# A six-stage transformer kernel on eight cores: the FP4 feed-forward stages tile by tile, the MoE scatter in two banks, the last W2 piece in two, fewer projections ahead of the first scores

## The chip, the cores and the metric

The program runs on the 8 cores of one Trainium2 chip, with no exchange between them. Cores 2b and 2b+1 both work on batch item b (512 tokens of width 128); they repeat the first four stages and each keeps half of the 512 query rows in the last two. The metric is the device time in microseconds of the slowest core. Engines: TensorE (PE, with its weight loads PEld), VectorE (DVE), ScalarE (ACT), GpSimd (POOL), SyncE (SP, which issues the DMAs). All values are 32-bit floats, or fp32r in some matmuls of the attentions.

## The reference

Six residual stages, each on a layer norm of x:

```
x = x + 0.5 * ffn0(ln(x))     # MoE, 32 experts, each takes its 8 top tokens
x = x + attn0(ln(x))          # 16 heads of 64, rotary, log-distance bias
x = x + 0.5 * ffn0(ln(x))     # the same MoE
x = x + 0.5 * ffn1(ln(x))     # FP4 FFN, 128 -> 352 -> 128
x = x + attn1(ln(x))          # 16 heads of 8, ALiBi, causal
x = x + 0.5 * ffn1(ln(x))     # the same FP4 FFN
```

The MoE stage ends with a scatter: the experts' outputs go back to the tokens that were chosen, weighted. The FP4 FFN rounds its input, its hidden values and its weights to a 4-bit grid in blocks of 16 along the last dimension:

```
scale = max(max|x| over 16, 6e-12) / 6
q     = nearest of {0, .5, 1, 1.5, 2, 3, 4, 6} to |x|/scale, signed, * scale
gate, y = q(x) @ q(Wg).T, q(x) @ q(Wu).T ;  out = q(silu(gate) * y) @ q(Wd).T
```

## The kernel before

Each engine has its own hand-written instruction stream; the order in the stream is the order of the work, and engines meet through semaphores alone. No planner is involved. Between stages there is a barrier: each engine drains (`end_stage`, L219) and waits for the other four (`barrier`, L227; the wait is recorded at L220). DVE and ACT do the layer norm's variance before they wait (`ln_stats`, L239, `ln_act`), and PE fills the time with dummy matmuls of an identity (`keep_warm`, recorded at L270).

**First and third stage** (`moe_pe` L295, `moe_act`, `moe_dve` L432). The weights W1 and W2 come in eight 1 MB pieces each, from one SP queue, followed in the first stage by `wqkv` and `wo0`. PE does the hidden layer expert group by expert group (L300), transposes (L310), the output layer (`expert_out`, L317), and the scatter, four matmuls into bank 7 (L392). DVE adds the whole bank to x (L489), drains, and then takes the statistics of the four tiles (`bn_stats`, L241), combines them (L245), and normalises (L252). In the third stage ACT still copies the FP4 weights to SBUF (L1496) after the scatter, so that it reaches the barrier last.

**Second and fifth stage** (`att_pe` L824, `att_act`, `att_dve` L1155, `att_pool`): scores on PE, bias and row minimum on DVE (L1181), exponential on ACT (L1050), transposes on PE (L894), evacuations on ACT and DVE (L804, L802), values (L911). The fifth stage begins with eight warm-ups, four transposes, the projections of Q and K in four head groups (`proj1`, L884) and of V (L971). Five Q/K projections stand ahead of V and one behind it, then come the first two score matmuls (L853), then the last two projections. DVE and ACT split K and Q into high and low parts (L1093, L1090, L1214, L1217) and mask Q (L1224). At the end of the stage DVE picks the core's own two tiles of x (L1284, L1285) between the last output scaling (L1281) and the residual (L1289). GpSimd clears a buffer of the stage, `VS1`, at the stage's start (L1319).

**Fourth and sixth stage**, the FP4 FFN (`fp4_pe` L600, `fp4_act` L648, `fp4_dve` L668, `fp4_pool` L728): four token tiles in the fourth stage (r = 0) and two in the sixth (r = 1), always in two halves p. For each half DVE normalises, finds the block scales (L495 to L497), scales (L501), makes a rounding constant from the exponent (L502, L503), adds and subtracts it (L559, L560) and multiplies back (L562). PE transposes (L609), ACT copies (L654), PE makes gate and up (L619), ACT does silu (L656). DVE multiplies the first half's hidden values (L687) and scales them, and GpSimd rounds them (L559, L560, L567). The second half is rounded by DVE with a magnitude from ACT (L659, then L714 to L716). PE transposes the hidden values (L630), ACT copies (L663), PE multiplies by the down weights (L637), and DVE adds to x (L722), one half at a time. Warm-ups stand before the first half (22 and 14), ahead of the hidden transposes (28 and 10), and between.

## Time and profile before

| | |
|---|---|
| median of 3 runs | 320.46 us (320.39 to 341.88) |
| profiled execution, device time | 323.44 us |
| its span, slowest core (core 5) | 321.7 us |
| spans of all cores | 318.6 to 321.7 us |
| PE busy on core 5 | 283.9 us, 88% of the span |
| DVE, ACT, POOL busy | 206.4, 192.2, 71.8 us (64%, 60%, 22%) |

Core 5's stages, read from its timeline by the start of the next stage's statistics or warm-ups: first MoE to 62.8 us, first attention to about 198, second MoE to 227.5, first FP4 FFN to 252.1, second attention to 302.5, last FP4 FFN to the end. Times in rows are from the start of the core's span. A line number is that of the kernel's source; a helper's line (L270, L241) stands for all its callers. PE rows count two records for an fp32 matmul and one for a transpose; PE spans overlap a little, since the ends are modelled. In a timeline the bracket at the end is the idle time of the engine before the row and what ended it.

### The profile page before, as it was taken

The page shows a single profiled execution, that of the slowest core. Times are in us where ns is not written, and L with a number is a line of the kernel's source. Part 1 is how long each engine was busy: PE and PEld are TensorE (multiplying, and loading weights), DVE is VectorE, ACT ScalarE, POOL GpSimd, SP SyncE. Part 2 cuts the span into 40 slices and gives each one's busy share as a digit, 9 for nine tenths or more (in the row PEclk, how much of TensorE's full clock was granted, in tenths as well). Part 3 has the DMA queues.
Part 4 walks back from the last instruction along what each step waited for, and adds up shares of the span by engine and source line. Part 5 has one row for each costly group of instructions (what it writes and reads, how often), then busy time and mean ns, then how long its engine had stood idle before and what let it go on. Part 6 is the DMA issues. An engine that isn't in the chain of part 4 may idle for free.

```text
span 321.7 us, 6545 instructions; the slowest of 8 cores (318.6 to 321.7 us)
## 1 busy us (share of the span) xinstructions
PE 283.9 (88%) x2349; PEld 198.3 (62%) x2349; DVE 206.4 (64%) x622; ACT 192.2 (60%) x426; POOL 71.8 (22%) x78
## 2 busy tenths in 40 slices
PE   4846768699989999999999998999989898998875
PEld 1611336574665666666676775858869767765754
DVE  3492373248877859686754425883897468777594
ACT  4530793248797786968797764401422667999511
POOL 6000000006573443525240010000005223300012
PEclk9995558789999999999999999999999999999999
DMA  7999999800973649577599999930200000000000
GB/s 160 319 314 350 316 344 328 272 2 25 170 159 95 143 95 220 147 196 181 160 184 277 333 327 348 339 146 4 84 1 2 1 0 2 0 2 4 0 2 16
DMA packets 14614, 48.80 MB, mean 152 GB/s; under 512 B 2198, under 2 KB 4566, under 8 KB 10486
## 3 DMA queue, kind: packets, MB, share of 16 engines
q1 hardware_dynamic: 14390, 48.26, 51.9%
q8 instruction: 19, 0.31, 0.4%
q10 hardware_dynamic: 192, 0.12, 0.2%
q14 instruction: 13, 0.11, 0.1%
HBM read 37.23 MB, written 0.13 MB: 116 GB/s over the span
## 4 chain that ended last, share of the span: by engine, by line
PE 59%; DVE 13%; DMA 11%; SPq 7%; issue 4%; ACT 4%; POOL 1%; POOLq 0%; DVEq 0%; ACTq 0%
DMA W<-in_w 11%; PE PS L894 11%; PE PS L911 9%; PE PS L270 5%; SPq L1409 5%; PE PS L846 4%; PE PS L847 4%; PE PS L867 3%; PE PS L941 3%; PE PS L317 3%; PE PS L300 2%; SPq L1405 2%; PE PS L1026 2%; DVE SS L1181 2%; ACT scr L1050 2%
## 5 line engine op out<-in xcount | busy, mean ns | idle before, releaser
L1050 ACT ACTIVATE scr<-SS,nmax 128x512 f32<-128x512 f32 (+1 forms) x96 | 65.7, 685 | 9.3 <-DVE nmax L1181 9.2
L894 PE MATMUL PS<-ident,scr 128*128 128x128 f32 x352 | 55.2, 276 | 1.4 <-ACT scr L1050 0.6
L894 PEld LDWEIGHTS PS<-ident,scr 128*128 128x128 f32 x352 | 41.1, 140 | 24.2 <-issue 17.5
L270 PE MATMUL PS<-ident 128*128 128x128 f32 x344 | 47.4, 290 | 3.2 <-DVEq L220 1.6
L270 PEld LDWEIGHTS PS<-ident 128*128 128x128 f32 x344 | 44.5, 203 | 6.6 <-DVEq L220 2.1
L1181 DVE CUSTOM_DVE_ANT_0 SS<-PS,W 128x512 f32<-128x512 f32 x64 | 43.3, 677 | 0.9 <-PE PS L840 0.7
L1161 DVE RECIPROCAL rsum<-sums 128x1 f32<-128x1 f32 x96 | 15.4, 161 | 28.2 <-PE PS L847 14.8
L300 PE MATMUL PS<-W,mTm 128*8 128x256 f32 x256 | 18.7, 440 | 8.0 <-DMA W<-in_w 7.2
L317 PE MATMUL PS<-W,hTm 128*8 128x128 f32 x512 | 19.4, 311 | 7.1 <-DMA W<-in_w 6.6
L804 ACT ACTIVATE PT_even<-PS 128x512 f32<-128x512 f32 x32 | 19.0, 593 | 8.8 <-PE PS L894 8.7
L804 ACT ACTIVATE PT_odd<-PS 128x512 f32<-128x512 f32 x32 | 19.0, 593 | 8.6 <-PE PS L894 8.6
L317 PEld LDWEIGHTS PS<-W,hTm 128*8 128x8 f32 x512 | 14.3, 99 | 11.6 <-DMA W<-in_w 8.5
L1299 POOL TENSOR_TENSOR RB<-rsum,one 128x512 f32<-128x512 f32 (+1 forms) x12 | 10.8, 897 | 47.3 <-DVE rsum L1161 47.3
L1050 ACT ACTIVATION_READ_ACCUMULATOR scr<-SS,nmax 128x1 f32 x96 | 18.8, 196 | 0.0
L1181 DVE CUSTOM_DVE_ANT_0 SS<-PS,Dm 128x256 f32<-128x256 f32 (+1 forms) x32 | 17.3, 541 | 1.6 <-PE PS L853 1.5
L300 PEld LDWEIGHTS PS<-W,mTm 128*8 128x8 f32 x256 | 6.6, 95 | 18.7 <-DMA W<-in_w 10.9
L867 PE MATMUL PS<-xT,wqkv 128*128 128x512 f32 x32 | 16.3, 595 | 0.4 <-ACT PT_odd L1072 0.4
L846 PE MATMUL PS<-KH_odd,QS_odd 128*128 128x512 f32 x32 | 15.3, 477 | 1.1 <-DVE nmax L1181 1.1
L1153 POOL TENSOR_TENSOR low_bits<-kcs,gat 128x512 f32<-128x512 f32 x7 | 9.0, 1279 | 31.7 <-ACT gat L1080 31.7
L1147 POOL TENSOR_TENSOR PT_odd<-PT_odd,sinT 128x512 f32<-128x512 f32 x1 | 1.3, 1275 | 65.1 <-ACT PT_odd L1072 65.1
L853 PE MATMUL PS<-K,QP 128*128 128x256 f32 (+1 forms) x32 | 13.4, 433 | 2.1 <-DVE nmax L1181 2.1
L418 ACT ACTIVATE W<-dist,cst 128x896 f32<-128x896 f32 x16 | 15.0, 1028 | 0.0
(242 smaller groups left out, 548.7 us busy)
## 6 DMA issues: line engine op xcount, KB each, us to landing
W<-in_w SPq DMA_DIRECT2D x32, 1024.0 KB, 16.5
KH_odd<-gat SPq DMA_DIRECT2D x16, 128.0 KB, 3.0
KL_odd<-low_bits SPq DMA_DIRECT2D x16, 128.0 KB, 3.5
wqkv<-in_wqkv SPq DMA_DIRECT2D x1, 1536.0 KB, 40.2
KH_even<-gat SPq DMA_DIRECT2D x12, 128.0 KB, 3.0
KL_even<-low_bits SPq DMA_DIRECT2D x12, 128.0 KB, 3.5
QS_odd<-scr SPq DMA_DIRECT2D x8, 128.0 KB, 3.9
QS_odd<-low_bits SPq DMA_DIRECT2D x8, 128.0 KB, 3.9
```

The source lines that it names most:

```text
L270: e.matmul(PS[:, bank, 0:P], ident[:, :], ident[:, :], start=True, stop=True)
L300: last = e.matmul(PS[32 * j:32 * j + NR, H_BANK[half], 0:HALF], mTm[:, j, NR * g:NR * g + NR], w1_sb[:, NJ * g + j, HALF * half:HALF * (ha ...
L317: last = e.matmul(PS[32 * j:32 * j + NR, 3, 0:D], hTm[:, c, j, NR * g:NR * g + NR], w2_sb[:, NJ * g + j, c, :], start=False, stop=(final a ...
L804: e.activation(dst, src, ACT.Copy).then_inc(g_(w, "probsT_ready"), 1)
L846: e.matmul(PS[:, bank, :], lhs, KH0[n % 2][:, h, :], start=True, stop=False)
L867: e.matmul(PS[:, 4 + k, :], wqkv[:, n, k, :], xT[:, :], start=True, stop=True).then_inc(g_(0, QK[k] + "_in_psum"), 1)
L894: last = e.transpose(PS[:, 2 + u % 2, k * P:(k + 1) * P], PP[:, u % 4, k * P:(k + 1) * P], ident[:, :])
L911: last = e.matmul(PS[M * h:M * h + M, 6, q0:q1], lhs, PT[w][n % 2][:, h, k, q0:q1], start=(k == 0), stop=(k == 3), skip_group_check=True)
L1050: e.activation(PP[:, u % 4, 0:wd_], scaled(U)[:, 0:wd_], ACT.Exp, bias=nmax[:, u % 4:u % 4 + 1], scale=-1.0, accum_out=sums[:, u % 4:u % 4 ...
L1161: e.reciprocal(rsum[:, n % 2, u:u + 1], sums[:, u % 4:u % 4 + 1]).then_inc(g_(w, "recip_ready"), 1)
L1181: e.tensor_tensor_reduce(scaled(U)[:, 0:wd_], PS[:, score_bank(w, U), 0:wd_], bias, scale=scale, scalar=BIG, op0=ALU.add, op1=ALU.min, acc ...
L1409: e.dma_start(W2[:, n * g:n * (g + 1)], a["w2"][g]).then_inc(s_w2[g], 16)
```

## The change

1. **FP4 FFN.** DVE works on x by halves that interleave. The rounding uses a magnitude that ACT makes (`ACT.Abs`, scaled) and two fused passes, so that the two exponent passes are gone. Gate, up and hidden values go tile by tile, with one bank each. In the fourth stage GpSimd rounds tiles 0 and 1 (a one-input maximum, an addition, a subtraction, the multiplication by the scale); DVE rounds tiles 2 and 3, where GpSimd does tile 2's last multiplication. In the sixth stage DVE rounds both tiles and GpSimd does tile 0's last multiplication. In the sixth stage PE transposes both halves of x before the first product. Warm-ups: 22 and 14 become 20 and 13; 28 become 6 ahead of tile 0 and 9 ahead of tile 1; 10 stay in the sixth stage.
2. **Stage ends.** The scatter writes two banks; DVE adds each half to x and takes its statistics before the drain, in stages one and three; the fourth stage's end does likewise by pair and single tile.
3. **W2.** In the first stage the eighth piece of W2 comes as two DMAs of half the hidden chunks each, in 1 KB runs; PE does the first half's matmuls, then waits for the second.
4. **Second attention.** Two projections move from ahead of the first scores to behind them; 8 warm-ups become 5; GpSimd clears `VS1` in the third stage, after the last hidden layer; at the end the last but one output projection `y(N - 2)` moves ahead of the last transposes, the output scaling ahead of the last reciprocals, and the choice of x ahead of the last output scaling.

```diff
-        WARM_LN, WARM_COPY, WARM_TOP8, WARM_QUANT, WARM_H, WARM_STEP = 3, 4, 5, (22, 14), (28, 10), 3
+        WARM_LN, WARM_COPY, WARM_TOP8, WARM_QUANT, WARM_H, WARM_STEP = 3, 4, 5, (20, 13), (6, 9, 10), 3
...
+                    if g < NR - 1:
+                        expert_out(range(NC1), g, False)
+                    else:
+                        expert_out(range(0, 2), g, False)
+                        expert_out(range(2, NC1), g, True)
...
+                last = e.matmul(PS[:, Y0_BANK[t // 2], t % 2 * P:(t % 2 + 1) * P], prob[:, t * P:(t + 1) * P], o_sb[:, :], start=True,
+                                stop=True, skip_group_check=True)
+                if t % 2:
+                    last.then_inc(s_y0, 1)
...
-            e.wait_ge(s_y0, r + 1)
-            xv = x[:, :, :].rearrange("p t d -> p (t d)")
-            ch(e.scalar_tensor_tensor(xv, PS[:, 7, :], 0.5, xv, ALU.mult, ALU.add))
+            for i in range(2):
+                e.wait_ge(s_y0, 2 * r + i + 1)
+                xv = x[:, 2 * i:2 * i + 2, :].rearrange("p t d -> p (t d)")
+                ch(e.scalar_tensor_tensor(xv, PS[:, Y0_BANK[i], 0:2 * P], 0.5, xv, ALU.mult, ALU.add))
+                last = ln_tiles(e, x, range(2 * i, 2 * i + 2))
+            last.then_inc(s_st, 1)
...
+            x_t(0)
+            if r == 0:
+                keep_warm(e, 6, WARM_COPY - 1)
+                product(0, 0)
+                product(0, 1)
+                x_t(1)
+                for k in range(1, TB):
+                    product(k, 0)
+                    product(k, 1)
+                for k in range(2):
+                    e.wait_ge(s_hx, f_tile(r, k) + 1)
+                    keep_warm(e, h_t_bank(k), WARM_H[k])
+                    h_t(k)
+                down(0)
+                down(1)
+                h_t(2)
+                keep_warm(e, 6, 2)
+                h_t(3)
+                down(2)
+                down(3)
+            else:
+                x_t(1)
+                keep_warm(e, 6, 2)
+                for k in range(TO):
+                    product(k, 0)
+                    product(k, 1)
+                keep_warm(e, 1, WARM_H[2])
+                h_t(0)
+                keep_warm(e, 1, 2)
+                down(0)
+                h_t(1)
+                down(1)
...
+            x_apply(0)
+            max0 = x_max(0)
+            x_apply(1)
+            clamp0 = x_clamp(0, max0)
+            inverse0 = x_inverse(0, clamp0)
+            x_scaled(0, inverse0)
+            max1 = x_max(1)
+            clamp1 = x_clamp(1, max1)
+            total0 = x_sum(0)
+            inverse1 = x_inverse(1, clamp1)
+            rounded0 = x_round(0, total0)
+            x_scaled(1, inverse1)
+            x_done(0, rounded0)
+            total1 = x_sum(1)
+            rounded1 = x_round(1, total1)
+            x_done(1, rounded1)
             if r == 0:
...
+                for k in (0, 2):
+                    h_prod(k)
+                    max0 = h_max(k)
+                    h_prod(k + 1)
+                    clamp0 = h_clamp(k, max0)
+                    max1 = h_max(k + 1)
+                    inverse0 = h_inverse(k, clamp0)
+                    h_scaled(k, inverse0)
+                    clamp1 = h_clamp(k + 1, max1)
+                    inverse1 = h_inverse(k + 1, clamp1)
+                    h_scaled(k + 1, inverse1)
+            else:
+                h_prod(0)
+                max0 = h_max(0)
...
+            for k in range(FT[r] - 2, FT[r]):
+                total = h_sum(k)
+                h_round(k, total)
+                if not on_pool(r, k):
+                    h_done(k)
...
+                if rounds_on_pool(r, k):
+                    e.wait_ge(s_hx, f_tile(r, k) + 1)
+                    e.wait_ge(s_ha, f_tile(r, k) + 1)
+                    mag = h_magnitude(r, k)
+                    ch(e.tensor_scalar(mag, mag, CLAMP, None, ALU.max))
+                    ch(e.tensor_tensor(t, mag, xs, ALU.add))
+                    ch(e.tensor_tensor(xs, mag, t, ALU.subtract))
                 else:
+                    e.wait_ge(s_hr, rounded_by_dve(r, k))
+                e.tensor_tensor(blocks(h_buffer(f_hq4, k)[:, 0:I4]), blocks(xs), bc(h_buffer(q_sc, k), NB4), ALU.mult)\
+                    .then_inc(s_qhp, 1)
...
-                keep_warm(e, 7, 8)
+                keep_warm(e, 7, 5)
...
-                proj1(2, 0)
...
-                proj1(3, 1)
             scores(0, 0)
             scores(0, 1)
...
+                proj1(2, 0)
+                proj1(3, 1)
                 proj1(2, 1)
                 proj1(3, 0)
...
+        def w2_halves(e, g):
+            src = a["w2"][g].rearrange("p (j c d) -> p j c d", j=NJ, c=NC1)
+            for c, done in ((0, s_w2[g]), (2, s_w2h)):
+                e.dma_start(w2_sb[:, NJ * g:NJ * (g + 1), c:c + 2, :], src[:, :, c:c + 2, :]).then_inc(done, 16)
...
+            pool.wait_ge(s_h, 4)
+            ch(pool.memset(VS1[:, :, :, :, :], 0.0))
```

On ACT, the fourth stage's order is: both halves' x magnitudes, the first x copy, silu of tile 0, the second x copy, silu of tile 1, magnitude of tile 0, silu of tile 2, magnitude of tile 1, silu of tile 3, the copy of tile 0's transposes, magnitudes of tiles 2 and 3, and the other three copies.

## Rows read from the trace of the kernel before

**Rows 1.** Chain of waits of core 5, first stage: start us, us, what, repeats.

```profile
22.91 35.56 DMA W<-in_w
...
58.51 1.10 PE PS L317 x32
...
62.78 4.55 PE PS L270 x20
```

**Rows 2.** Timeline of core 0, end of first stage: start, length (us), engine, line.

```profile
60.31 1.16 PE L392 MATMUL PS<-o_sb,gat 128*128 128x128 f32 x8 [0.49 <-ACT o_sb L420]
...
61.51 0.69 DVE L489 SCALAR_TENSOR_TENSOR x<-PS,x 128x512 f32<-128x512 f32 x1 [9.68 <-PE PS L392]
...
62.30 2.50 PE L270 MATMUL PS<-ident 128*128 128x128 f32 x20 [0.83 <-DVEq L220]
...
62.34 0.87 DVE L241 BATCH_NORM_STATS2 st<-x 128x6 f32<-128x128 f32 x4
...
64.64 1.07 PE L277 MATMUL PS<-ident,xn 128*128 128x128 f32 x4
```

**Rows 3.** Busy time by stretch, core 5: header, three stretches.

```profile
core 5: us, PE busy (x) PEld busy (x) DVE busy (x) ACT busy (x) POOL busy (x), PEclk, DMA share, GB/s
22.00:24.00 2.00, 0.48 (x8) 0.21 (x12) 1.79 (x7) 1.98 (x3) 0.00 (x0) 0.69 1.01 311
...
60.00:62.00 2.00, 1.89 (x8) 1.60 (x8) 0.01 (x1) 1.50 (x3) 0.00 (x0) 0.57 0.97 289
...
314.00:316.00 2.00, 0.60 (x6) 0.53 (x6) 1.69 (x7) 0.57 (x2) 1.34 (x2) 1.00 0.00 0
```

**Rows 4.** Timeline of core 5, first FP4 FFN and its end.

```profile
227.57 0.38 DVE L245 BATCH_NORM_AGGREGATE mv<-st 128x2 f32<-128x6 f32 x4
...
236.59 0.44 PE L609 MATMUL PS<-ident,xn 128*128 128x128 f32 x2 [0.35 <-DVE xn L562]
...
237.50 2.63 PE L619 MATMUL PS<-wgu,xT 128*128 128x352 f32 x8 [0.47 <-ACT xT L654]
...
247.33 1.57 PE L637 MATMUL PS<-wd,f_hT 128*128 128x128 f32 x12
...
251.52 0.42 DVE L722 SCALAR_TENSOR_TENSOR x<-PS,x 128x256 f32<-128x256 f32 x1 [2.16 <-PE PS L637]
...
252.99 0.38 DVE L245 BATCH_NORM_AGGREGATE mv<-st 128x2 f32<-128x6 f32 x4
```

**Rows 5.** Groups of GpSimd instructions, shapes apart: count, busy us, mean ns, idle.

```profile
L1427 POOL TENSOR_SCALAR_AFFINE_SELECT SS<-dist 128x448 f32<-128x448 f32 x2 | 1.1, 558 | 0.1
...
L559 POOL TENSOR_TENSOR q_xs<-q_xs,q_m 128x352 f32<-128x352 f32 x1 | 0.9, 928 | 14.2 <-DVE q_m L503 14.2
...
L567 POOL TENSOR_TENSOR f_hq<-q_xs,q_sc 128x352 f32<-128x352 f32 x1 | 0.8, 786 | 0.1
```

**Rows 6.** Chain of waits of core 5, start of the second attention.

```profile
260.25 0.86 PE PS L884 x2
```

**Rows 7.** Timeline of core 5, first and fourth score step of the second attention.

```profile
261.27 0.42 DVE L1181 CUSTOM_DVE_ANT_0 SS<-PS,Dm 128x256 f32<-128x256 f32 x1 [1.53 <-PE PS L853]
...
266.06 0.67 DVE L1181 CUSTOM_DVE_ANT_0 SS<-PS,Dm 128x512 f32<-128x512 f32 x1
```

**Rows 8.** Timeline of core 5, end of second attention and last FFN.

```profile
300.72 0.97 PE L941 MATMUL PS<-wo,gat 128*128 128x128 f32 x4
...
301.96 0.42 DVE L1289 TENSOR_TENSOR xo<-PS,xo 128x256 f32<-128x256 f32 x1
...
309.56 0.51 DVE L687 TENSOR_TENSOR f_h<-f_sg,PS 128x352 f32<-128x352 f32 x1
...
311.20 0.52 DVE L501 SCALAR_TENSOR_TENSOR q_xs<-f_h,q_ri 128x352 f32<-128x352 f32 x1
...
315.47 0.55 PE L630 MATMUL PS<-ident,f_hq 128*128 128x128 f32 x3 [1.40 <-POOL f_hq L567]
...
319.42 0.29 DVE L722 SCALAR_TENSOR_TENSOR xo<-PS,xo 128x128 f32<-128x128 f32 x1 [1.55 <-PE PS L637]
```

More of the change, by code:

```diff
@@ L237, in ln_dve, with ln_tiles @@
             ln_apply(e, src, range(tiles))
+        def ln_tiles(e, src, tiles):
+            for t in tiles:
+                last = e.bn_stats(st[:, t, :], src[:, t, :])
+            return last
         def ln_stats(e, ch, l, src, tiles):
-            for t in range(tiles):
-                last = e.bn_stats(st[:, t, :], src[:, t, :])
-            last.then_inc(s_st, 1)
+            if l not in (1, 3, 4):
+                ln_tiles(e, src, range(tiles)).then_inc(s_st, 1)
             e.wait_ge(s_st, l + 1)
@@ L610, in gate_up @@
                 last.then_inc(s_fxt, 1)
-                if p == 0:
-                    keep_warm(e, 6, WARM_COPY - 1)
-                e.wait_ge(s_fxT, n + 1)
-                at(e, s_hm, n if nt == 2 else 2 * r)
-                for bank, half, sem in ((2, 0, s_ga), (4, I4, s_up)):
-                    for k in range(nt):
-                        t = nt * p + k
-                        last = e.matmul(PS[:, banks(r, p, bank).start + k, 0:I4], xT[:, t * P:(t + 1) * P], wgu[:, half:half + I4],
-                                        start=True, stop=True)
-                    last.then_inc(sem, 1)
@@ new lines, in h_t, with down @@
+            def h_t(k):
+                i = f_tile(r, k)
+                if on_pool(r, k):
+                    e.wait_ge(s_qhp, pool_tiles(r, k))
+                else:
+                    e.wait_ge(s_qhd, r + 1)
+                at(e, s_hqT, i - 1)
+                for c in range(3):
+                    last = e.transpose(PS[:, h_t_bank(k), c * P:(c + 1) * P], h_buffer(f_hq4, k)[:, c * P:(c + 1) * P], ident[:, :])
+                last.then_inc(s_tph, 1)
+            def down(k):
+                e.wait_ge(s_hqT, f_tile(r, k) + 1)
+                bank = DOWN_BANK[r][k]
+                cols = k * P if r == 0 and k == 1 else 0
+                for c in range(3):
+                    last = e.matmul(PS[:, bank, cols:cols + D], f_hT[:, k // 2, k % 2, c, :], wd[:, c, :],
+                                    start=(c == 0), stop=(c == 2), skip_group_check=True)
```

364 lines of the change are left out of this document (214 added, 150 removed).

## The prediction, made before the changed kernel was run

> **What bounds the kernel now.** I read three views in order. First the chain of waits in order of time, because only what lies on it can change the end. In the first stage the chain is the load of the weights: one wait of 35.56 us that ends with the last W2 piece at 58.47, then the 32 matmul records of that piece, 1.10 us [rows 1]. From there on it runs through whichever engine is late. So a stage has to be priced by its own chain, and shares of busy time say little. Second the timeline at the borders of the stages. At the first border PE's warm-ups (62.30, 2.50 us) end just where the first transposes start (64.64): warm-ups and layer norm are level there [rows 2]. In the first FP4 FFN DVE does nearly everything in turn, and the second half of x reaches PE only at 236.59, 9.0 us behind the variance at 227.57 [rows 4]. In the last FFN the path goes DVE, GpSimd, PE: the transposes at 315.47 waited for GpSimd [rows 8]. Third the stretches of busy time for TensorE's clock: 0.69 of full between 22 and 24 us, where PE was busy 0.48 us of 2, yet 1.00 between 314 and 316 with 0.60 us of 2 [rows 3].
>
> **Time base.** The profiled execution took 323.44 us, of which 321.7 are the span of core 5. That is 3.0 us (0.9%) over the median of 320.46. Core 5 had 0.57 of the clock at 60 to 62 us [rows 3], and its warm-ups took 4.55 us against 2.50 us on core 0 [rows 1, 2]. All terms below are differences of a few passes, so I carry them to the median unscaled.
>
> **First stage and its border.** Half of the last piece's matmuls now run before the second half has landed: minus 0.55 us, half of 1.10 [rows 1]. The piece comes in 1 KB runs instead of 8 KB; the nearest row with short runs is `wqkv` (1.5 KB), moving at 60 to 62 us, with 289 GB/s against 311 in the weights' stretch [rows 3]. 1.05 MB then takes 3.63 instead of 3.37 us, plus 0.25. Net minus 0.3, bounds minus 0.55 and 0. SP issues one DMA more, ahead of `wqkv` and `wo0`; it only waits for loads there, so 0.
>
> The scatter in two banks lets DVE start after about 0.6 us instead of 1.2 (1.16 for the four matmuls, then 0.04 of hand-over) [rows 2]. Then a residual of half the width (0.42, the 256-column row at 251.52 [rows 4]), two tiles' statistics (0.44, half of 0.87), and both again, with hand-overs: DVE is done 2.45 us after the scatter began. Before, its drain opened the barrier at 62.30, 1.99 us after 60.31. So the barrier opens 0.5 us later, since the statistics now stand ahead of the drain. The variance comes 0.35 us earlier (2.58 us after the scatter's start, before 0.87 us behind 62.34). What waits behind the barrier is PE's ten warm-ups, and they were level with the layer norm: the transposes move 0.5 us back. The earlier variance is hidden. Sum here: **plus 0.2 us**, bounds minus 0.5 (warm-ups not on the path) and plus 0.8 (no gain from W2 and a later barrier). At the third stage's end ACT, with its weight copies, opens the barrier, so there the 0.35 us count; they are in the next term.
>
> **First FP4 FFN.** On core 5's clock the variance is at 227.2 instead of 227.57. The x part on DVE is now ten wide passes of about 0.42, four small ones of 0.2 (estimate) and four normalisations of 0.25 (estimate), in turns between the halves so that hardly any pass waits for the one before: the first half is rounded at 232.5, as before, the second at 234.0 instead of 236.5. The clearing that went from DVE to GpSimd is worth 0.1 at most. A tile's two products take 1.3 us (eight records 2.63 [rows 4]); PE does them from 233.65 on, with the second half's transposes (0.45) behind tile 0, so tile 1's are ready at 236.9. In DVE's stream tile 1's product stands ahead of tile 0's clamp, reciprocal and scaling; a tile's five steps take 2.16 us (309.56 to 311.72 [rows 8]), four of them behind that wait, so tile 0 is scaled at 238.8, and ACT's magnitude of it is there at 239.3 (0.5, an estimate from DVE's 0.52 for the width).
>
> GpSimd then has a one-input pass, two two-input passes of 0.93 and the multiplication of 0.79 [rows 5]. No row shows a one-input arithmetic pass over 352 columns. The bounds are the select over 448 columns, 0.56 us, and a two-input pass, 0.93; I scale the select to 0.48 since it too reads one tensor. With 0.07 of hand-over each (estimate) a tile takes 3.4 us: tile 0 at 242.7, tile 1 at 246.1, tile 2's multiplication at 247.0. DVE's tiles 2 and 3 are rounded about 247, because ACT's magnitudes for them stand behind its copy of tile 0's transposes. The Trainium skill (GPSIMD Engine Reference, section 4.1, Engine selection) speaks against this: elementwise work belongs on VectorE, GpSimd being about 2 times slower for two inputs and near line rate for one. The rows agree on the size (0.93 against 0.52). By the rule all four tiles would be rounded by DVE, about 1.65 us each behind its last scaling at 243.4, to 250.0; the split ends at 247.0, as both engines work at once.
>
> Behind tile 1, PE has twelve transposes, of which nine are left (0.115 each, from 2.50 for 20 [rows 2]), four down products (0.71 each; two took 1.57 with their end [rows 4]), two warm-ups and a wait for an ACT copy: 4.6 us, to 250.7. The last residual, one tile's statistics and the drain give the variance at 251.4; before 252.99 [rows 4]. **Minus 1.6 us.** Bounds: minus 0.7 (one-input pass 0.93, twice), minus 2.2 (all GpSimd passes as short as the select, when DVE's tiles hold). The 28 warm-ups that go cost or give nothing: PE waited for GpSimd's tiles anyway.
>
> **Second attention.** Two projections leave the path to the first score: 0.86 for the key projection [rows 6], half for the query's half width, 1.3 us. The first score step comes at 260.0 instead of 261.27. The moved ones then stand ahead of the third score, behind two DVE steps, two splits and a mask that it waits for anyway; about 0.2 shows. The fourth step, 266.06 before [rows 7], moves 1.1 forward, and the rest with it. **Minus 1.1**, bounds 0 and minus 1.3. Three warm-ups fewer: 0, they end before the layer norm; `VS1`'s clearing goes to a stage where GpSimd is idle: 0.
>
> **Its end and the last FFN.** The last residual started at 301.96 behind the choice of x; PE's last product ended at 301.69 [rows 8]: minus 0.25. `y(N - 2)` and the last transposes only change places: 0. In the FFN the second half of x is rounded 2 us earlier, but PE now transposes both halves before the first product, so tile 0's products are ready at about 309.6, level with DVE's 309.56 before [rows 8]. Then come five steps for tile 0, the same five for tile 1 (2.07 each with fewer waits), sum and rounding of tile 0 (1.07), GpSimd's 0.79 and hand-overs: PE starts tile 0's transposes at 315.75, where it was 315.47. The end behind it keeps its shape, 315.47 to 319.42. **Plus 0.3 for both**, bounds minus 0.4 and plus 0.8.
>
> **Sum.** 0.2 - 1.6 - 1.1 + 0.3 = -2.2 us: 318.3 against the median, 321.2 on the profile's base.
>
> **Rivals.**
> - The clock falls in the FFNs. With 6 and 9 warm-ups for 28, PE stands idle about 2 us before tile 0 and 1 us before tile 1, and about 2.6 us before 315.75. For it: the fall at 22 to 24 us with 0.48 of 2 us busy; against it: no fall at 314 to 316 with 0.60 [rows 3]. The price is what core 5 paid: scatter 1.89 for 1.16 and warm-ups 4.55 for 2.50 [rows 1 to 3], 2.8 us, and the slowest of eight cores sets the time. 318.3 + 2.8 = 321.1, slower than before; it decides from a cost of 2.2 us on. The Trainium skill (TensorE: Matmul & The Clock Gate, Part 1) has it that "the default state is throttled, and activity releases the throttle"; the row at 22 to 24 us agrees. Chance 0.16.
> - The moved projections come back at the third score: DVE waits there as long as it won. Against it stand the splits and the mask between the first and fourth step. 319.4. Chance 0.15.
> - The last FFN gains after all, because DVE has no idle stretch before 309.6 and its shorter x part counts: minus 1.5 more, 316.8. Against it: PE's order. Chance 0.10.
> - W2's halves don't do what they say, the short runs landing later by as much as PE wins: 318.6, inside the forecast's own range.
>
> **Numbers.** The forecast, 318.3, has 0.52 with its own range of 317.2 to 319.6; what is left, 0.07, lies outside all cases. From 316.6 to 321.2 the range takes in the third rival, the second and most of the first. About 2% (6.4 us) is what a measurement of this kernel tells from no change; no case reaches it, so within 0.92, and 0.04 on each side for what I have not seen.
>
> **What would show it.** PE's warm-ups at the first border end about 0.5 us later behind the scatter's start; GpSimd's maximum over 352 columns near 0.5 us and its tiles 3.4 us apart; variance to variance around the first FFN about 24.2 us instead of 25.4; the first score step 1.3 us earlier behind the variance; transposes of tile 0 in the last FFN about where they were. Wrong would be: a clock under 1.00 in an FFN, a GpSimd tile of over 4 us, or a fourth score step that has not moved.

## The result and the profile after

The changed kernel took 323.53, 326.03 and 326.76 us, against 320.39 to 323.00 us for the kernel before, run beside it: **1.0118 times the kernel before, with a 95% interval of 1.0062 to 1.0175**, about 3.8 us slower where 318.3 us were forecast. (In its other three runs, 344.45 to 347.02 us, and in one of the kernel before, 341.88 us, some of the cores ran at a lower clock throughout, and every comparison here leaves such runs out.)

The table is worked out from the rows of all eight cores in each trace: the median core's time between marks that every kernel has. e2, e5, e7 and e10 are experiments below.

| stretch, us | before | after | e2 | e5 | e7 | e10 |
|---|---|---|---|---|---|---|
| A: first scatter to the next stage's transposes | 4.32 | 4.98 | 4.98 | 5.79 | 4.98 | 4.03 |
| B: from there to the third stage's transposes of `prob`, the routing weights (L353, after L375) | 139.91 | 139.42 | 139.43 | 139.42 | 139.41 | 139.88 |
| C: from there to the variance of the first FFN | 21.26 | 21.01 | 21.00 | 21.01 | 21.00 | 21.01 |
| D: variance to variance, first FFN | 25.43 | 25.50 | 25.46 | 23.50 | 25.46 | 23.50 |
| E: variance to fourth score step | 13.06 | 12.09 | 12.09 | 11.77 | 12.09 | 11.78 |
| F: fourth step to variance, last FFN | 37.00 | 36.69 | 36.67 | 36.68 | 36.68 | 36.68 |
| G: variance to tile 0's transposes | 12.43 | 13.48 | 13.47 | 14.74 | 11.67 | 11.67 |
| H: from there to the end | 6.23 | 7.75 | 6.24 | 6.22 | 6.40 | 6.39 |

Summed, the median core of the changed kernel is 1.3 us slower from the first scatter on (forecast for the whole: 2.2 faster). The start of the scatter itself lies anywhere from 58.5 to 60.5 us in the traces' medians and is left out. The slowest core sets the time, and the profiled execution shows it apart from the others (us of each core and its mean granted clock):

```profile
core 0: 324.3 us, clock 0.931
...
core 3: 319.4 us, clock 0.946
```

In the three runs the slowest core was 4.9, 1.1 and 4.1 us over the median core; in the runs of the kernel before that stood beside the experiments it was 1.6 to 2.3 us on average. So there are two losses: in the stages, on every core, and, in two of the three runs, at the slowest core.

**First FFN.** The chain of waits of core 3 (start, us, what), from tile 0's magnitude to the last down products; the variances on both sides are at 223.53 and 249.12:

```profile
234.86 0.51 ACT q_e L718
...
235.55 1.10 POOL q_e L912
...
236.72 0.93 POOL q_m L913
...
237.72 0.93 POOL q_xs L914
...
238.73 0.79 POOL f_hq L917
...
239.56 0.55 PE PS L653 x3
240.11 3.44 PE PS L288 x18
243.55 0.65 PE PS L653 x3
```

It runs through GpSimd. The one-input maximum (L912) takes 1.1 us, longer than the two-input passes behind it (0.93, as in [rows 5]). A tile takes 3.96 and 3.92 us (235.55, 239.51, 243.43), not 3.4. The chain hands over to the warm-ups (L288) only because they ran at half clock. The timeline of the same core shows what else happened there (start, us, engine, line, shapes, idle time before it and its releaser):

```profile
223.53 0.38 DVE L263 BATCH_NORM_AGGREGATE mv<-st 128x2 f32<-128x6 f32 x4
...
237.18 0.50 DVE L809 TENSOR_SCALAR q_sc<-q_sc 128x22 f32<-128x22 f32 x1
238.78 0.77 DVE L809 TENSOR_SCALAR q_sc<-q_sc 128x22 f32<-128x22 f32 x1
239.56 0.55 PE L653 MATMUL PS<-ident,f_hq 128*128 128x128 f32 x3 [2.98 <-POOL f_hq L917]
239.95 3.60 PE L288 MATMUL PS<-ident 128*128 128x128 f32 x18
242.66 1.53 POOL L917 TENSOR_TENSOR f_hq<-q_xs,q_sc 128x352 f32<-128x352 f32 x2
```

TensorE waited 2.98 us for tile 0, and the 18 warm-up records behind it took 3.60 us, where 20 took 2.50 in [rows 2]. The stretches of busy time of core 3 give the granted clock (the column behind POOL's) there and in the last FFN:

```profile
238.00:240.00 2.00, 0.44 (x4) 0.44 (x5) 1.90 (x6) 0.00 (x0) 1.92 (x3) 1.00 0.00 0
240.00:242.00 2.00, 2.00 (x14) 2.00 (x13) 1.29 (x3) 1.23 (x3) 1.84 (x3) 0.61 0.00 0
242.00:244.00 2.00, 2.00 (x11) 1.76 (x10) 1.67 (x4) 0.00 (x0) 1.92 (x3) 0.54 0.00 0
...
310.00:312.00 2.00, 0.62 (x6) 0.63 (x7) 1.88 (x4) 0.04 (x1) 0.79 (x1) 1.00 0.00 0
312.00:314.00 2.00, 1.98 (x11) 1.69 (x10) 0.00 (x0) 0.45 (x1) 0.00 (x0) 0.53 0.00 0
314.00:316.00 2.00, 1.42 (x7) 1.02 (x6) 0.29 (x1) 0.49 (x1) 0.00 (x0) 0.50 0.11 33
```

The clock fell to its lower level (1.2 of 2.4 GHz) in both FFNs, and the same stretches of the other cores show it on **all eight**. Before, it was 1.00 throughout both FFNs on all of them. Each time TensorE had waited 2.94 to 2.99 us, on every core.

**Last FFN.** The timeline of core 3, answering [rows 8]:

```profile
311.38 0.55 PE L653 MATMUL PS<-ident,f_hq 128*128 128x128 f32 x3 [2.94 <-POOL f_hq L917]
312.50 1.65 PE L661 MATMUL PS<-wd,f_hT 128*128 128x128 f32 x6
315.38 1.65 PE L661 MATMUL PS<-wd,f_hT 128*128 128x128 f32 x6 [0.58 <-ACT f_hT L722]
317.06 0.29 DVE L841 SCALAR_TENSOR_TENSOR xo<-PS,xo 128x128 f32<-128x128 f32 x1 [2.58 <-PE PS L661]
```

A tile's down products take 1.65 us, and 5.68 us lie between tile 0's transposes and the last residual, 3.95 in [rows 8]. Nothing covers the fall here.

**First border.** TensorE's timeline at the scatter, on core 0, then on core 3, which had no fall there:

```profile
59.27 2.07 PE L418 MATMUL PS<-o_sb,gat 128*128 128x128 f32 x8 [0.47 <-ACT o_sb L447]
62.43 4.64 PE L288 MATMUL PS<-ident 128*128 128x128 f32 x20 [1.09 <-DVEq L234]
66.86 1.06 PE L295 MATMUL PS<-ident,xn 128*128 128x128 f32 x4
```

```profile
58.38 1.16 PE L418 MATMUL PS<-o_sb,gat 128*128 128x128 f32 x8 [0.49 <-ACT o_sb L447]
61.03 2.50 PE L288 MATMUL PS<-ident 128*128 128x128 f32 x20 [1.49 <-DVEq L234]
63.36 0.60 PE L295 MATMUL PS<-ident,xn 128*128 128x128 f32 x4
```

Core 0's granted clock was 0.50 in every stretch from 58 to 68 us; its warm-ups and transposes took 2.6 us longer than core 3's, and it is the slowest core. On core 3 the barrier opens 2.65 us behind the scatter's start (1.99 in [rows 2]), after an idle wait of 1.49 us.

**Second attention.** Core 3's first score step (L1372), and the work that it hangs on:

```profile
249.12 0.38 DVE L263 BATCH_NORM_AGGREGATE mv<-st 128x2 f32<-128x6 f32 x4
...
252.46 0.35 DVE L1434 TENSOR_SCALAR xTo<-xT,cst 128x256 f32<-128x256 f32 x1 [1.26 <-ACT xT L302]
...
256.43 0.42 DVE L1372 CUSTOM_DVE_ANT_0 SS<-PS,Dm 128x256 f32<-128x256 f32 x1 [0.56 <-PE PS L1041]
```

It comes 7.31 us behind the variance, 8.28 in [rows 4, 7]. This gain is kept: the fourth step is 0.97 us earlier.

### The profile page after: what moved, and what is told of

It reads as the page before. It is cut to its first block, busy times and chain, and to the rows that moved or that the text cites. A ratio compares the mean times of both kernels' runs of the same rounds, so it can differ in the third digit from the quotient of the medians.

```text
span 324.3 us, 6462 instructions; the slowest of 8 cores (318.8 to 324.3 us)
## 1 busy us (share of the span) xinstructions
PE 281.9 (87%) x2301; PEld 196.5 (61%) x2301; DVE 205.6 (63%) x618; ACT 195.6 (60%) x434; POOL 73.6 (23%) x83
## 4 chain that ended last, share of the span: by engine, by line
PE 59%; DVE 12%; DMA 11%; SPq 7%; issue 5%; ACT 3%; POOL 2%; POOLq 1%; DVEq 0%; ACTq 0%
PE PS L1082 11%; DMA W<-in_w 11%; PE PS L1099 10%; SPq L1604 5%; PE PS L1034 4%; PE PS L1035 4%; PE PS L288 4%; PE PS L1055 3%; PE PS L1129 3%; PE PS L339 3%; PE PS L319 2%; PE PS L661 2%; PE PS L1217 2%; SPq L1600 2%; PE PS L1114 1%
## 5 line engine op out<-in xcount | busy, mean ns | idle before, releaser
L288 PE MATMUL PS<-ident 128*128 128x128 f32 x296 | 42.9, 297 | 3.4 <-DVEq L234 1.7
L288 PEld LDWEIGHTS PS<-ident 128*128 128x128 f32 x296 | 40.0, 210 | 6.7 <-DVEq L234 2.1
L1372 DVE CUSTOM_DVE_ANT_0 SS<-PS,W 128x512 f32<-128x512 f32 x64 | 43.4, 678 | 0.9 <-PE PS L1028 0.7
L992 ACT ACTIVATE PT_even<-PS 128x512 f32<-128x512 f32 x32 | 18.9, 592 | 9.4 <-PE PS L1082 9.4
L319 PE MATMUL PS<-W,mTm 128*8 128x256 f32 x256 | 17.8, 425 | 7.5 <-DMA W<-in_w 6.6
L1372 DVE CUSTOM_DVE_ANT_0 SS<-PS,Dm 128x256 f32<-128x256 f32 (+1 forms) x32 | 17.3, 542 | 0.9 <-PE PS L1041 0.8
L457 DVE TENSOR_SCALAR W<-W,cst 128x896 f32<-128x896 f32 x16 | 11.0, 686 | 5.0 <-ACT W L445 5.0
```

The source lines that it names most:

```text
L288: e.matmul(PS[:, bank, 0:P], ident[:, :], ident[:, :], start=True, stop=True)
L319: last = e.matmul(PS[32 * j:32 * j + NR, H_BANK[half], 0:HALF], mTm[:, j, NR * g:NR * g + NR], w1_sb[:, NJ * g + j, HALF * half:HALF * (ha ...
L992: e.activation(dst, src, ACT.Copy).then_inc(g_(w, "probsT_ready"), 1)
L1372: e.tensor_tensor_reduce(scaled(U)[:, 0:wd_], PS[:, score_bank(w, U), 0:wd_], bias, scale=scale, scalar=BIG, op0=ALU.add, op1=ALU.min, acc ...
```

## The experiments

**e1_warm_last and e2_warm_both: does the clock cost the time?**

```
-  WARM_H = (6, 9, 10)
+  WARM_H = (6, 9, 22)      # e1: last FFN alone
+  WARM_H = (18, 12, 22)    # e2: both FFNs
```

> The changed kernel with 22 warm-ups instead of 10 ahead of tile 0's transposes in the last FFN, so that TensorE does not stand idle for 2.9 us there. Theory A (the idle wait lets the clock fall to its lower level, and the fall costs time because nothing covers it in the last FFN): granted clock 1.00 to the end of the down products on all cores; first transposes of tile 0 to the end of the span 6.2 us (before 6.23, changed kernel 7.25 to 7.99), time 1.0 to 1.7 us under the changed kernel's. Rival B (the fall is there but the end is set by VectorE and GpSimd): the clock holds and the tail stays at 7.3 to 8.0 us. In the first FFN nothing changes: 25.5 us from variance to variance, clock still at 0.5 for 3.4 us.

> As e1_warm_last, and in the first FFN 18 and 12 warm-ups instead of 6 and 9 ahead of the transposes of tiles 0 and 1. Theory A: the clock holds at 1.00 through both FFNs. In the first FFN the fall cost little, because TensorE waits for GpSimd's tile 1 until 243.43 us anyway (warm-ups at half clock end at 243.55): variance to variance 25.3 instead of 25.5 (minus 0.1 to 0.3 us against e1). Rival C (the fall is what ate the first FFN's gain): 24.2 us as predicted, 1.3 us under e1.

Measured: e1 1.0080 (1.0051 to 1.0110), e2 1.0066 (1.0035 to 1.0096). Both intervals overlap that of the changed kernel (1.0062 to 1.0175), so the times alone don't decide; the stages do. In e1 the clock held at 1.00 through the hidden tiles of the last FFN on all cores, and H is 6.19 to 6.24 us on seven of them (on core 3 the 3.94 us from tile 0's transposes to the last residual are there as well, but its span ends later behind them). TensorE on core 0 of e1:

```profile
307.97 5.07 PE L288 MATMUL PS<-ident 128*128 128x128 f32 x44
313.31 0.55 PE L653 MATMUL PS<-ident,f_hq 128*128 128x128 f32 x3 [0.26 <-POOL f_hq L917]
...
314.43 0.94 PE L661 MATMUL PS<-wd,f_hT 128*128 128x128 f32 x6
```

The down products take 0.94 us again: theory A, and rival B falls. In e2 the clock held in the first FFN on all cores, and D is still 25.46. The fall there cost 0.05 us at the median core and at most 0.37 (core 5, 25.82 against 25.45), since TensorE waited for GpSimd's tile 1 in any case; rival C falls. G is 13.47 in both: the last FFN is late for another reason too.

**e4_before_idle: the same wait in the kernel before.**

```
-  WARM_H = (28, 10)
+  WARM_H = (6, 2)
```

> The kernel before, with its warm-ups ahead of the hidden tiles cut from 28 to 6 in the first FFN and from 10 to 2 in the last: nothing else of the change. Theory A: TensorE then stands idle 4.7 us and 3.4 us, the granted clock falls to 0.5 in both FFNs on all cores, the tail of the last FFN grows from 6.23 to about 7.5 us and the first FFN by 0.3 to 1.0 us; 1.5 to 2.3 us slower than the kernel before. Rival (the order of the changed FFN itself brings the fall): clock 1.00, time as before within 0.5 us.

Measured: 1.0094 (1.0062 to 1.0127). The clock fell in the first FFN on all cores and in the last on six. H was 7.28 to 7.53 us on those six and 6.25 on two; D grew from 25.43 to 27.47, more than the 0.3 to 1.0 expected, because there the hidden transposes and the down products themselves ran at half clock. Core 0:

```profile
246.28 1.54 PE L630 MATMUL PS<-ident,f_hq 128*128 128x128 f32 x6 [4.53 <-POOL f_hq L567]
...
248.47 2.77 PE L637 MATMUL PS<-wd,f_hT 128*128 128x128 f32 x12
```

With the warm-ups the same products took 1.57 us [rows 4]. The 28 warm-ups were worth 2.0 us there: they kept the clock up through a wait of 4.5 us. The prediction's price of nothing was meant for the changed kernel, and there it holds (25.50, and 25.46 in e2). On the two cores without a fall in the last FFN (3 and 5), the clock held through a wait of 3.18 us, so a wait of this length doesn't bring a fall each time.

**e3_dve_rounds and e5_dve_act: what sets the first FFN's end?** Both let VectorE round all four tiles.

```
 def rounds_on_pool(r, k):
-    return r == 0 and k < 2
+    return False
...
                     h_scaled(k + 1, inverse1)
+                    if k == 0:
+                        for i in range(2):
+                            total = h_sum(i)
+                            h_round(i, total)
...
 # e5 only, ScalarE's order:
-  h_t(0); magnitude(2); magnitude(3); h_t(1)
+  h_t(0); h_t(1); magnitude(2); magnitude(3)
```

> As e2_warm_both, but VectorE rounds all four tiles of the first FFN (tiles 0 and 1 right behind tile 1's scaling); GpSimd only multiplies tiles 0 to 2 by their scales. Ten warm-ups ahead of tile 0, two ahead of tile 1, twelve ahead of tile 2. Theory D (GpSimd's one-input pass of 1.09 us and its four passes per tile are what sets the first FFN's end, tile 1 at 243.4 us): tile 3 is ready at about 21 us behind the variance, variance to variance 23.4 to 24.2 us instead of 25.5. Rival (the prediction's reading of the rule: VectorE with all four tiles ends later than the split): 26 us or more.

> As e2_warm_both, with VectorE rounding all four tiles of the first FFN. Against e3_dve_rounds, where that gave 25.95 us from variance to variance without a fall of the clock: ScalarE copies tile 1's transposes ahead of the magnitudes of tiles 2 and 3 (in e3 the copy stood behind them and TensorE waited 2.54 us for it), and eleven warm-ups in place of twelve. Theory D (GpSimd's four passes per tile set the first FFN's end): VectorE is done with tile 3 at 20.5 us behind the variance as in e3, the end follows 2.6 us behind, 23.1 us in all instead of 25.45 of e2. Rival E (VectorE is simply the fuller engine, the rule's opposite): 25.5 us or more again.

Both have 10 and 2 warm-ups ahead of the first two tiles and 22 in the last FFN, and e3 has 12 (e5 11) ahead of tile 2. e3 measured 1.0115 (1.0077 to 1.0152), D 25.95 without a fall and 27.5 with one. Its theory seemed to fail, but TensorE's rows of core 3 show a mishap of the experiment:

```profile
243.56 0.94 PE L661 MATMUL PS<-wd,f_hT 128*128 128x128 f32 x6 [2.54 <-ACT f_hT L723]
244.34 2.84 PE L288 MATMUL PS<-ident 128*128 128x128 f32 x24
247.02 0.49 PE L653 MATMUL PS<-ident,f_hq 128*128 128x128 f32 x3
```

Tile 1's copy stood behind two magnitudes in ScalarE's queue, and the warm-ups behind it held tile 2 back, which GpSimd had ready at 244.46 (243.67 and 0.79 more). With the copy moved, e5 has D at 23.50 on every core, where e2 has 25.46: theory D, 1.96 us. VectorE is done with tile 3 about 20.5 us behind the variance, which is at 224.91 on core 3:

```profile
244.90 0.52 DVE L835 TENSOR_TENSOR f_hq<-PS,q_sc 128x352 f32<-128x352 f32 x1
```

Then TensorE has only that tile's transposes and two down products left. The split had GpSimd's tile 1 at 19.9 us, with three tiles' transposes and all four down products still behind it. The whole of e5 measured 1.0012 (0.9987 to 1.0037): a fall in the last FFN's x part took 1.3 to 1.6 us of G back on six of eight cores. Such a fall is seen in eight of the experiments, on one to six cores, where TensorE waits 1.35 and 0.86 us for the two halves of x.

**e7_last_order: why is tile 0 late in the last FFN?**

```
 # TensorE (and 17 warm-ups for 22)
-  x_t(1); keep_warm(e, 6, 2); product(0, 0); product(0, 1); product(1, 0); product(1, 1)
+  keep_warm(e, 6, 2); product(0, 0); product(0, 1); x_t(1); product(1, 0); product(1, 1)
 # VectorE
                 max1 = h_max(1)
+                total = h_sum(0)
+                h_round(0, total)
                 clamp1 = h_clamp(1, max1)
 # ScalarE: silu(0) ahead of its copy of x's second half
```

> As e2_warm_both, with another order in the last FFN: products of tile 0 ahead of the second half's transposes on TensorE, and VectorE's sum and rounding of tile 0 ahead of tile 1's clamp, reciprocal and scaling; 17 warm-ups instead of 22, since the wait is shorter. Theory H (the 1.04 us that the last FFN lost between variance and tile 0's transposes come from these two orders): 11.1 to 11.9 us from the variance to tile 0's transposes instead of 13.47 (before 12.43), the end of the span 1.5 to 2.0 us earlier behind the variance than in e2. Rival (the smaller passes over x and their hand-overs are what costs): 13 us or more.

Measured: 0.9984 (0.9956 to 1.0012), 0.8% under e2. G is 11.67 on all cores (1.80 less than in e2) and H 6.40 (0.16 more): theory H, 1.64 us in all. VectorE's first hidden pass on core 5, where the variance is at 298.23:

```profile
304.45 0.53 DVE L798 TENSOR_TENSOR PS<-f_sg,PS 128x352 f32<-128x352 f32 x1 [1.12 <-PE PS L641]
```

With tile 0's products ahead, VectorE starts on them 6.22 us behind the variance, for 7.22 in e2: that is 1.0 us of the gain. The other 0.8 us come with the second order, with tile 0's rounding ahead of tile 1's clamp, reciprocal and scaling. The two orders were not tried apart.

**e8_warm_border, e6_border_undo, e9_w2_whole, e13_halves_only, e14_scatter_only: the first border.**

```
 # e8, on e2
+  keep_warm(e, 7, 2)        # between the halves of the last W2 piece
+  keep_warm(e, 6, 6)        # behind the first scatter, ahead of the drain
-  keep_warm(e, 7, 10)       # behind the barrier
+  keep_warm(e, 7, 4)
 # e6, on e2: scatter in bank 7 alone, one residual, statistics behind the drain
 # e9, on e2: w2_load for all eight pieces, no w2_halves
 # e13, on the kernel before: w2_halves for the last piece
 # e14, on the kernel before: scatter in two banks, statistics ahead of the drain
```

> As e2_warm_both, with six warm-ups behind the first scatter, ahead of TensorE's drain, two between the halves of the last W2 piece, and four instead of ten behind the barrier. Theory F: the 1.49 us in which TensorE waited at the barrier are filled, and the warm-ups behind the barrier no longer hold the transposes back: transposes 3.9 to 4.2 us behind the scatter instead of 4.98, no fall of the clock between 57 and 68 us on at least 7 of 8 cores, 1.0 to 2.5 us under e2. Rival G: falls on 3 of 8 cores as in e2, and only the 0.9 us gained on the others.

> As e2_warm_both, with the stage ends of the kernel before: scatter in one bank, one residual over the full width, statistics behind the drain. Theory F (the later barrier lets TensorE stand idle 1.49 us in place of 0.83, and holds the ten warm-ups back): the transposes of the next stage start 4.33 us behind the scatter as in the kernel before instead of 4.98, the clock at the border falls on fewer cores (of the kernels with the changed border it fell on 11 of 32 cores with a loss of 1.5 to 2.6 us, of those with the old border on 2 of 16), and the time is 0.5 to 1.5 us under e2's, although the variance behind the third stage comes 0.25 later. Rival G (the falls at the border come from the weights' stream alone): as many falls as in e2 (3 of 8 cores), time within 0.4 us of e2.

> As e2_warm_both, with the last W2 piece loaded whole, as in the kernel before. Open since e6_border_undo, where the old stage end still had the clock fall on 3 of 8 cores at the first border: theory I (the halves bring the falls, since TensorE's last work on the weights is then cut in two with two waits of 0.8 us): a fall with a cost at the border on at most 1 of 8 cores, scatter as late as in e2 within 0.5 us (59.4), time 1.0 us or more under e2. Rival (falls belong to the weights' stream in either form; 2 of 16 with the whole piece was chance): 2 to 4 of 8 cores, time as e2 within 0.5 us. If the halves gain what the prediction said, the scatter comes 0.3 us later than in e2.

> The kernel before with one part of the change alone: the last W2 piece in two halves. Theory I (the halves cut TensorE's work on the last piece in two waits and bring the falls at the border): transposes later than 6 us behind the scatter on 2 to 4 of 8 cores, 0.5 to 1.5 us slower than the kernel before. Rival (the halves do what the prediction said): at most 1 core, 0.3 us faster, scatter no later than in the kernel before.

> The kernel before with one part of the change alone: scatter in two banks, with residual and statistics by halves ahead of the drain, at the first and third stage's end. Theory F (the later barrier and TensorE's longer wait of 1.49 us bring the falls): transposes 4.98 us behind the scatter instead of 4.33, later than 6 us on 2 to 4 of 8 cores, 0.5 to 1.5 us slower than the kernel before. Rival (falls come with the halves): at most 1 core; the variance behind the third stage 0.25 us earlier, time within 0.4 us of the kernel before.

Measured: e8 1.0033 (1.0004 to 1.0062), e6 1.0047 (1.0020 to 1.0074), e9 1.0038 (1.0011 to 1.0066), e13 1.0036 (1.0006 to 1.0066), e14 0.9987 (0.9967 to 1.0007). Counting the cores whose transposes came more than 6 us behind the scatter, over all traces of this study:

| stage end | cores with such a fall |
|---|---|
| old border, whole piece (before, e4, e11) | 2 of 24 |
| old border, halves (e6, e13) | 5 of 16 |
| new border, whole piece (e9, e14) | 6 of 16 |
| both changed (after, e1, e2, e3, e5, e7, e12, e15) | 24 of 64 |
| both changed, warm-ups of e8 (e8, e10) | 0 of 16 |

The counts are small (two to eight traces to a row of the table, and the cores of one trace are hardly independent). They suggest, without proof, that either part alone brings falls; F, which wanted e6 to lose them, and I, which wanted e9 to, are not borne out. By time, none of e6, e8 and e9 can be told from e2 (1.0035 to 1.0096). (The table has one column that they bend: in e5, with four falls, the median core's A is 5.79.) The halves alone cost 0.36%, as I expected, with an interval only just clear of 1. The scatter alone costs nothing in the mean, against F, because B and C give back what A loses. Its profiled execution has falls of 1.6 us on three cores, and its slowest core is still only 1.8 us over the median: a fall doesn't show in the time in every case. What both parts have in common is a longer wait around the scatter. In e13 TensorE waits once more, for the second half, and in e14 longer for the barrier; the rows are of core 5 and of core 7:

```profile
59.25 0.62 PE L321 MATMUL PS<-W,hTm 128*8 128x128 f32 x16 [1.66 <-DMA W<-in_w]
60.36 2.08 PE L400 MATMUL PS<-o_sb,gat 128*128 128x128 f32 x8 [0.49 <-ACT o_sb L428]
63.28 4.24 PE L271 MATMUL PS<-ident 128*128 128x128 f32 x20 [0.84 <-DVEq L221]
```

```profile
60.24 1.16 PE L397 MATMUL PS<-o_sb,gat 128*128 128x128 f32 x8 [0.49 <-ACT o_sb L426]
62.89 4.13 PE L274 MATMUL PS<-ident 128*128 128x128 f32 x20 [1.49 <-DVEq L220]
```

With e8's warm-ups the waits are filled; on its core 3:

```profile
59.93 1.16 PE L419 MATMUL PS<-o_sb,gat 128*128 128x128 f32 x8 [0.49 <-ACT o_sb L450]
60.93 2.80 PE L288 MATMUL PS<-ident 128*128 128x128 f32 x20
63.97 1.10 PE L295 MATMUL PS<-ident,xn 128*128 128x128 f32 x4 [0.24 <-DVE xn L270]
```

A falls to 4.03, 0.3 us under the kernel before. But of the 0.95 us against e2, B takes 0.46 back (139.89). (On four cores C is 0.6 us longer too, but as long a C stands on one to three cores of six other traces, so it is not e8's.) So the stages gain little, and the rest of e8's worth must lie in the slowest core; e15 bears on that.

**e11_proj_only: the second attention's part alone, on the kernel before.** proj1(2, 0) and proj1(3, 1) stand ahead of the third score, as in the change.

> The kernel before with one part of the change alone: the two projections moved from ahead of the first score step to ahead of the third. First score step 1.0 to 1.3 us earlier behind the variance (8.27 before), fourth step 12.1 or 11.8 instead of 13.06, everything else as in the kernel before; 0.8 to 1.3 us faster than the kernel before. Rival (the second attention's gain needs the shorter wait behind a later FFN): no gain at the fourth step.

Measured: 0.9946 (0.9919 to 0.9972), about 1.7 us faster. E is 11.78 on all cores, 1.28 under the kernel before; B, D, G and H are as before. On core 5:

```profile
251.06 0.38 DVE L245 BATCH_NORM_AGGREGATE mv<-st 128x2 f32<-128x6 f32 x4
...
254.05 0.35 DVE L1243 TENSOR_SCALAR xTo<-xT,cst 128x256 f32<-128x256 f32 x1 [0.91 <-ACT xT L284]
...
258.05 0.42 DVE L1181 CUSTOM_DVE_ANT_0 SS<-PS,Dm 128x256 f32<-128x256 f32 x1 [0.24 <-PE PS L853]
```

The first step comes 6.99 us behind the variance; in the changed kernel it was 7.31, because the selection of the core's own columns (L1434 there, L1243 here) began 3.34 instead of 2.99 us behind the variance. Seven experiments have 6.98 and five have 7.3. ScalarE's copies end at the same place in both kinds; what holds VectorE for 0.35 us is not in the rows, and stays open.

**e12_pool_alone: what does GpSimd's one-input pass cost by itself?** e5 with three passes more, whose results nobody reads.

```
+            if r == 0:
+                ch(e.tensor_scalar(xs, xs, CLAMP, None, ALU.max))
+                ch(e.tensor_tensor(t, t, xs, ALU.add))
+                ch(e.tensor_scalar(xs, xs, CLAMP, None, ALU.max))
```

> As e5_dve_act, with three passes more on GpSimd behind its last tile of the first FFN, over 352 columns, whose results nobody reads: a maximum with a constant, a two-input sum, a maximum again, while VectorE has only the residual and the statistics to do. Theory J (the one-input maximum costs 1.09 us by itself): 1.05 to 1.10 us each again, two-input sum 0.93. Rival K (VectorE's work on the same tiles slowed it): 0.5 to 0.8 us where VectorE stands idle.

The timeline of GpSimd on core 3:

```profile
245.69 1.09 POOL L926 TENSOR_SCALAR q_xs<-q_xs 128x352 f32<-128x352 f32 x1
246.87 0.93 POOL L927 TENSOR_TENSOR q_m<-q_m,q_xs 128x352 f32<-128x352 f32 x1
247.88 1.08 POOL L928 TENSOR_SCALAR q_xs<-q_xs 128x352 f32<-128x352 f32 x1
```

1.09 and 1.08 us, as the two passes of the changed kernel. VectorE was at work beside all four, on different things: scaling and products there, the last rounding and residuals here. That the length stays the same within 0.01 us speaks for theory J. So do all cores of the traces that have this pass (after, e1, e2, e6, e12): it takes 1.087 to 1.093 us where VectorE is busy for 94 to 97% of it, and 1.083 to 1.087 where VectorE is busy for 80 to 81%. A pass with VectorE wholly idle, which would exclude rival K, is not among them.

**e10_best and e15_best_cold: the mends together, with and without the border's warm-ups.** e10 is e5, e7 and e8 in one kernel, with `WARM_QUANT = (20, 18)` for `(20, 13)`; e15 leaves e8 out.

> The mends together: VectorE rounds all four tiles of the first FFN (e5_dve_act), the orders of e7_last_order in the last FFN, the warm-ups of e8_warm_border at the first border, and 18 in place of 13 warm-ups ahead of the last FFN's x, where e5's clock fell on 6 of 8 cores. By the parts: 1.95 us from e5, 1.65 from e7, 0.4 from e8 in the stages, and no core that falls behind at the border (1.6 us and more on the slowest core): first FFN 23.5 us, transposes of tile 0 in the last FFN 11.7 us behind the variance, clock 1.00 on all cores from the border to the end of the down products; 3 to 5.5 us under e2, 1.0 to 3.5 us under the kernel before. Rival (what one border wins the next stage takes): as e7, 0.998 of the kernel before.

> e10_best without the warm-ups of e8_warm_border at the first border, all else the same. If the falls at the border set the slowest core: transposes later than 6 us behind the scatter on 2 to 4 of 8 cores, those cores' spans 1.5 to 2.5 us over the others', 1.0 to 2.5 us over e10_best (0.988 to 0.991 of the kernel before). Rival (the slowest core is set by the weights' stream, and the falls are only seen beside it): within 0.6 us of e10_best, 0.983 to 0.985.

e10 measured 318.39 us beside 323.58 of the kernel before: **0.9832 (0.9794 to 0.9869)**, faster than the kernel before, and so than the changed one, though it did not run beside that. D is 23.50, G 11.67, A 4.03, and the clock is 1.00 on all cores from 52 us until the down products of the last FFN; the slowest core is 1.1 us over the median one. e15 measured 0.9906 (0.9874 to 0.9938). Its stages are those of e10 but for A and B; four cores fell at the border, three of them are its slowest (317.4, 317.7 and 318.5 us), while cores 1 to 3, without a fall, end at 315.1 to 315.3 as e10's median core does. The two ratios differ by 0.7% and their intervals just miss each other, and each was taken beside other runs of the kernel before. So the falls at the border are the likely cause of most of the 0.7%, but not all of it is shown to be theirs: e8 also has the transposes 0.95 us earlier, and core 6 of e15, without a fall, ends at 316.4 us with a scatter that starts about 1 us later.

## Why the prediction was wrong

- **First FFN.** Of the forecast minus 1.6, 0.35 stood ahead of the variance (measured: minus 0.25, in C) and 1.2 behind it (24.2 for 25.4); D measured plus 0.07. The scaling of tile 0 came 0.3 us earlier than forecast (11.3 behind the variance). What failed is the price of the one-input pass: 1.09 us, above both bounds (0.48 and 0.93). The two-input pass was taken as its upper end because it reads more, and no row showed a one-input arithmetic pass. The two passes, each 0.61 us too long, make the tiles 3.96 and 3.92 us instead of 3.4 and put tile 1 at 19.9 us behind the variance instead of 18.9. The work behind it took 5.7 us instead of 5.3. The Trainium skill (GPSIMD Engine Reference, section 4.1, Engine selection) was weighed and set aside: its rule that elementwise work belongs on VectorE would have given 23.5 us (e5, with ScalarE's copy of tile 1 moved as well), where the prediction had worked out a later end for it, with VectorE's roundings all behind the last scaling. Put directly behind the first two scalings they cost the path little. The same row's "1-input is roughly line-rate" is contradicted here: 1.09 us for 352 columns, where VectorE's passes over that width take 0.52.
- **Last FFN**, forecast with an unchanged end. G was mis-sized: plus 0.5 forecast, plus 1.05 measured. Tile 0's products reached VectorE 7.2 us behind the variance, where the prediction's figures give about 6.8 (6.5 before), and e7 gains 1.8 us by the order on TensorE and the order on VectorE. H is the rival that was given 0.16: the clock falls on all eight cores and costs 1.0 to 1.75 us. Its evidence was in [rows 3]: the row against it (1.00 at 0.60 us busy of 2) was a stretch with a wait of 1.40 us ahead of its transposes [rows 8], and the prediction itself had worked out a wait of 2.6 us. The rival's place and condition were right; in the first FFN its price was 0.05 us at the median core and 0.37 at most, in the last 1.5.
- **Second attention**, forecast minus 1.1, measured minus 0.97 at the fourth step. The step holds: 1.28 us in e11, and the rival in which the third score takes the gain back falls. F, with the choice of x (forecast minus 0.25), gave minus 0.31; the other orders changed at that stage's end were not tried apart.
- **First stage and border**, forecast plus 0.2. The barrier opened 0.66 us later (0.5 forecast) and the transposes came as much later, of which B gave 0.49 back. W2's halves do not gain their 0.3: the scatter's start scatters between 58.5 and 60.5 us over the traces' medians, with halves and without, and alone they measured 1.0036. What the step left out is the second use of a wait: the prediction priced the barrier's delay, and priced the clock in the FFNs, but not the clock at this border, although [rows 1, 3] showed core 5 losing 2.8 us right there. The slowest core sets the time, so a fall on a few cores can cost as much as one on all, though in e14 it did not.
- **The sum.** From the first scatter on, 3.5 us lie between forecast and measured on the median core: the first FFN (D) has 1.3 of them, the fallen clock of the last (H) 1.5, its order (G) 0.5.
- **The base.** 320.46 was the low end of what the kernel before does: its five runs beside the changed kernel averaged 321.7 us, those beside the experiments 322.7 to 323.5. That is about 1 of the 7 us between forecast and result. The changed kernel was not run again beside the experiments; against 322.7 to 323.5 its mean of 325.4 would be 2 to 2.7 us slower, not 3.8.

## What to carry to other kernels

Whoever moves work between engines moves TensorE's waits as well: list what TensorE will wait for after the change, at the stage borders too, and fill those waits with products whose result nobody reads before judging the change itself. An operation on an engine for which no row stands has no upper bound from another kind of operation. Where the slowest of eight cores sets the time, ask of a loss not only how large it is but on how many cores it can strike.

## What the runs showed of the hardware

- GpSimd's maximum with a constant over 352 columns takes 1.09 us, its two-input sum 0.93 (e12, and the changed kernel's rows).
- VectorE's clamp of 22 columns (one tensor in, read from SBUF) takes 0.17 to 0.18 us where no GpSimd pass runs beside it. In the changed kernel it took 0.50 and 0.77 us on core 3 and about as long on every core, each time to 0.03 or 0.04 us behind the end of the GpSimd pass that was running (237.68 behind L913, which ended at 237.64; 239.55 behind L917, which ended at 239.51). In the kernel before, a clamp that began 0.04 us ahead of such an end took 0.18 us and did not wait for the next pass. The passes of VectorE that stand beside them, 0.51 to 0.53 us, were not longer than elsewhere. The Trainium skill (GPSIMD Engine Reference, section 1, Specifications) says that GpSimd's SBUF interfaces are shared with VectorE, with contention when VectorE's instruction runs in a 2-port performance mode or has two SBUF inputs. The two clamps agree with the sharing; they have one SBUF input, and no run shows in which mode they ran. In e5 no clamp ran beside a GpSimd pass, and none was longer than 0.18 us.
- The granted clock fell to 0.50, the lower of its two levels, behind waits of 1.35 and 0.86 us with little work between them (last FFN's x part, on none to six cores of a trace), not only behind waits of 3 us. It doesn't fall each time: waits of 0.97 and 0.64 us at the same place in the kernel before brought no fall on any core, and a wait of 3.18 us in e4 brought none on two.
